# Value products ahead of both passes' score products in TensorE's order, in a kernel of two transformer layers

**Trace summary.** One profiled execution on the slowest core, in us unless ns is written; L12 is line 12 of the kernel. 1 busy time (PEld: TensorE's weight loads), 2 busy tenths in 40 slices (PEclk: granted clock), 3 DMA queues, 4 the chain that ended last, 5 costly groups with the idle time before them and its releaser, 6 DMA issues.

```text
span 1778.9 us, 33253 instructions
## 1 busy us (share of the span) xinstructions
PE 1725.3 (97%) x12974; PEld 1058.3 (59%) x12974; DVE 1043.4 (59%) x2240; ACT 806.0 (45%) x1657; POOL 893.8 (50%) x1315
## 2 busy tenths in 40 slices
PE   7999999999999989999999999989999999999998
PEld 3567778565666755333333333247777777777776
DVE  4675744272254368888888888525555544455445
ACT  2313231213243233677677777735555544445522
POOL 3353130044021260899999999925555544455412
PEclk8999999999999999999999999999999999999999
DMA  6100002114365479020232111000000000010001
GB/s 198 27 25 2 4 1 78 71 53 126 112 192 181 143 226 220 17 68 23 62 76 45 59 55 60 12 25 2 2 2 2 2 2 2 1 32 2 2 1 48
DMA packets 85030, 100.50 MB, mean 56 GB/s; under 512 B 11198, under 2 KB 69758, under 8 KB 84734
## 3 DMA queue, kind: packets, MB, share of 16 engines
q1 hardware_dynamic: 78618, 86.60, 17.0%
q0 software_dynamic: 3456, 9.44, 2.0%
q10 hardware_dynamic: 2800, 2.34, 0.4%
HBM read 70.31 MB, written 27.26 MB: 55 GB/s over the span
## 4 chain that ended last, share of the span: by engine, by line
PE 86%; DVE 6%; ACT 3%; DMA 2%; issue 2%; POOL 1%; SPq 0%; DVEq 0%; ACTq 0%; POOLq 0%
PE PS L1278 7%; PE PS L2082 7%; PE PS L2057 7%; PE PS L2462 6%; PE PS L1287 6%; PE PS L2042 6%; PE PS L2540 5%; PE PS L2517 5%; PE PS L2467 3%; PE PS L2501 3%; PE PS L614 3%; PE PS L2054 2%; PE PS L706 2%; PE PS L2547 2%; PE PS L565 2%
## 5 line engine op out<-in xcount | busy, mean ns | idle before, releaser
L2339 POOL TENSOR_TENSOR arena<-arena 128x512 f32<-128x512 f32 x327 | 404.5, 1280 | 27.7 <-ACT arena L2183 27.7
L2284 DVE CUSTOM_DVE_ANT_0 arena<-PS,arena 128x1024 bf16<-128x1024 f32 x256 | 306.9, 1222 | 64.8 <-PE PS L2042 59.0
L2744 POOL TENSOR_SCALAR arena<-arena 128x384 f32<-128x384 f32 (+1 forms) x256 | 142.8, 569 | 253.3 <-DVE arena L2653 253.3
L2183 ACT ACTIVATE arena<-PS 128x512 f32<-128x512 f32 x327 | 185.6, 599 | 70.8 <-PE PS L2057 70.8
L2625 ACT ACTIVATE arena<-arena 128x385 f32<-128x385 f32 (+1 forms) x256 | 151.4, 594 | 127.1 <-DVE arena L2662 127.1
L2057 PE MATMUL PS<-arena 108*128 108x512 bf16 x512 | 185.3, 383 | 7.3 <-DVE arena L2292 5.2
L2042 PE MATMUL PS<-arena 96*128 96x512 bf16 x512 | 153.2, 380 | 3.3 <-DVE arena L2248 1.7
L2662 DVE CUSTOM_DVE_ANT_0 arena<-PS,arena 128x384 f32<-128x384 f32 (+1 forms) x256 | 123.3, 538 | 53.4 <-PE PS L2504 39.9
L2082 PE MATMUL PS<-arena 128*17 128x512 f32 x1024 | 144.8, 598 | 0.1
L1278 PE MATMUL PS<-arena 128*128 128x512 f32 x320 | 142.3, 602 | 1.7 <-ACT arena L1432 1.0
L2057 PEld LDWEIGHTS PS<-arena 108*128 108x128 bf16 x512 | 48.8, 97 | 147.1 <-ACT arena L2183 60.9
(11 more groups left out here) (359 smaller groups left out, 3236.8 us busy)
## 6 DMA issues: line engine op xcount, KB each, us to landing
arena<-in_L_ffn_W SPq DMA_DIRECT2D x16, 1024.0 KB, 7.8
bias<-arena SPq DMA_DIRECT2D x8, 1024.0 KB, 6.3
arena<-bias SPq DMA_DIRECT2D x16, 512.0 KB, 3.3
parts<-arena SPq DMA_DIRECT2D x24, 256.0 KB, 3.6
arena<-parts SPq DMA_DIRECT2D x96, 64.0 KB, 2.4
arena<-parts SPq DMA_DIRECT2D x48, 128.0 KB, 5.0
ye<-arena SPq DMA_DIRECT2D x7, 512.0 KB, 3.0
ya<-arena SPq DMA_DIRECT2D x7, 512.0 KB, 4.7
```

Source lines behind the costliest of these rows:

```text
L2183: h = e.activation(Pt[n % 16], PS[:, i, :], ACT.Sigmoid, scale=-1.0)
L2284: e.tensor_tensor_reduce(junk[z % 2], ps, A4[:, t, :], 1.0, 3e38, ALU.add, ALU.min, mr[G % 2][:, z % 16:z % 16 + 1]).then_inc(s_ttr, 1)
L2339: e.tensor_tensor(Pt[n % 16], Pt[n % 16], W[G // 4 % 2][:, WI[k], :], ALU.mult).then_inc(s_wp, 1)
```

**Starting point.**

- time, median of 3: 1783.27 us (1780.37 to 1787.59)
- the profiled execution: 1780.69 us, span 1778.9 us
- PE busy: 1725.3 us (97%)
- DVE busy: 1043.4 us (59%)
- ACT busy: 806.0 us (45%)
- POOL busy: 893.8 us (50%)

**Reference program.**

```python
Q, K, V = (proj(Wq, bq), proj(Wk, bk), proj(Wv, bv))
lam = LAMBDA_MAX * jnp.exp(-ALPHA * u_prev.reshape(Bb))
use_sparse = lam >= SPARSE_THRESHOLD
scores = jnp.einsum('bhqd,bhkd->bhqk', Q, K) * scale
bias = lam[:, None, None, None] * prior_bias[None, None]
dense_out = jnp.einsum('bhqk,bhkd->bhqd', jax.nn.softmax(scores + bias, axis=-1), V)
...
out = jnp.where(use_sparse[:, None, None, None], sparse_out, dense_out)
...
x = x + _L0_attn_ref(_L0_cond_ref(x, ...), ...)
x = x + _L0_ffn_ref(_L0_cond2_ref(x, ...), ...)
x = x + _L1_attn_ref(_L1_cond_ref(x, ...), ...)   # _L1_cond_ref is the attention above
x = x + _L1_ffn_ref(_L1_cond2_ref(x, ...), ...)
```

**Change tried.** In TensorE's program of the loop the call of `values` moves from behind the second tile's score product to ahead of the first tile's. The other engines' programs are as before.

```diff
             if s == 2:
                 prepared(w, range(4, 7))
             tiles = again(s)
+            if summed(s):
+                values(*summed(s))
             if tiles:
                 score_t(tiles[0])
             if 10 <= s < LAG:
...
                 scores(s)
             if tiles:
                 score_t(tiles[1])
-            if summed(s):
-                values(*summed(s))
             if s in LATE:
                 prep(LATE[s])
             if mask_turn(s):
```

**After the run.** New time over old: 1.0205, so slower.

The changed kernel takes 1819.00 us (median of 3, 1818.13 to 1821.84) against 1783.27 us: ratio 1.0205, 95% interval 1.0181 to 1.0229, so 35.7 us slower. The granted TensorE clock is the same (0.991 after, 0.993 before).

What follows compares the result with a forecast made beforehand. The prediction took GpSimd's work plus its supply gaps to set the pace. Sixteen group-first stalls of up to 0.9 us, 14 us at most, were halved to +7 us on 1783 us: 1790 us, range 1774 to 1806.

Steps and rivals of the forecast that it cites:

- the pace is GpSimd's work plus the gaps in its supply: Attention loop: GpSimd's weighting multiply takes 183.2 of 200 us; TensorE matters only through how far ahead it may run.
- only the value step's own waits move with it: TensorE's loop: moved value products carry their waits, before 9.3 us for GpSimd and 2.1 us for ScalarE's copy.
- the first step of a group stalls up to 0.9 us more for ScalarE's copy of its bank: First value step of each 16-unit group, asked a unit earlier: sixteen groups x 0.9 us, 14 us at most.
- GpSimd's queue covers half of it: Of the first steps' 14 us at most, GpSimd's queued tiles cover the rest, so half is taken: +7 us.
- asking with six instead of eight tiles issued is mostly harmless: Most value steps: GpSimd has queued tiles; the queue can run dry only where four TensorE-weighted tiles pass it.
- VectorE could get its scores with fewer gaps (the case for a faster kernel): Value products between score pairs save half of GpSimd's 8.1 us per 200 us: 1774 us; chance of over 0.5% faster 0.22.

Runs made afterwards that it cites:

- the stalls removed: Against the changed kernel: side operations directly behind the value step, bank copy one unit earlier, normalisation ahead of VectorE's bound; 1792.91 us against 1783.22 us, ratio 1.0056.

**Why the prediction was wrong.**

The forecast was 1790 us, +7 us, with 1774 to 1806 as its range; measured were 1819.0 us, +35.7 us. The side was right, with a chance of only 0.40 and for a reason that is the smaller part; the size was far off.

Two terms for what follows. The second pass's score tiles, and the side operations (mask transposes, row bounds, gathers, closings), share a ring of three PSUM banks. The tile of every fourth head in it is weighted by VectorE, which frees its bank late.

- **That the pace is GpSimd's work plus the gaps in its supply: right as a sum, not shown as the cause.** GpSimd's multiplies stayed (404.5 and 405.1 us), its idle time rose by 34.6 us, and the kernel by 35.7 us. As its work is fixed, this had to agree whichever engine sets the pace. Before, GpSimd never waited for ScalarE from 735 to 813 us, and TensorE's value products waited for it; at masks and closings it ran dry (1.2 to 3.2 us), so there it waited for TensorE's work. The Trainium skill says in "Perfetto Trace Analysis", section "Identifying the Most-Contended Engine", that matmul busy share is no good measure of how near TensorE is to its limit. The trace agrees: from 730 to 1130 us TensorE shows 398.6 of 400 us busy before the change, and 399.8 us in the kernel with the new order and the stalls removed, which is 10 us slower.
- **That only the value step's own waits move with it: wrong, and the main error.** The value products were also about 1 us of TensorE work between the fourth head's tile and the next taker of its bank. Moved ahead, they no longer cover VectorE's release of that bank. TensorE's idle time for VectorE's tile in the loop grew from 4.5 to 34.8 us: 23.1 us ahead of mask transposes, row bounds and closings (up to 0.9 us each), the rest ahead of score tiles. With only the 30 value steps moved that stand ahead of such a side operation, these waits came back (22.7 us) and the kernel lost 14 us. With 82 others moved, the waits stood at score tiles (27.1 us in 37 places, against 4.3 us in nine before) and the kernel again lost 14 us. The forecast had no term for this release.
- **That the first step of a group stalls up to 0.9 us more for ScalarE's copy of its bank: right; that GpSimd's queue covers half of it: open.** TensorE stood idle 9.8 us for it in 12 places (up to 1.0 us). The forecast's upper bound was 14 us and it took 7. With just those 16 steps moved the kernel lost 14 us, for 8.2 us of such idle time, so nothing seems covered; the shorter queue of these steps is in that number, and GpSimd ran dry by 0.86 us in groups where it had no gap before. But with all steps ahead and the side operations behind the value step, a copy one unit earlier took 12.3 us of this wait away and gave 3 us. The step of 1.71 us that the forecast read for this wait holds another one inside: the second half of its weight loads stood 0.55 us for GpSimd's tile.
- **That asking with six instead of eight tiles issued is mostly harmless: too low.** It was put at nothing. With both stalls removed and all steps still ahead, 10 us of loss were left, more than the whole forecast of 7 us, and GpSimd ran dry by 1.0 us in each group without masks or closings. Asking two units later as well took the kernel to 1773.8 us, 0.5% under the kernel before.
- **That VectorE could get its scores with fewer gaps (the case for a faster kernel): wrong.** Its idle time ahead of its bounds for TensorE's scores grew from 59.0 to 99.8 us.

The main cause, then, is stalls of TensorE that the old order covered: above all for VectorE's release of a ring bank (30 us more idle time), and for ScalarE's copy of the accumulation bank (9.8 us). With both removed, and the new order kept, 26 of the 36 us came back (1792.9 us against 1783.2 us). The rest is put down to the shorter queue of tiles ahead of GpSimd; that is argued from GpSimd's gaps and TensorE's longer waits for its tiles. The parts are not additive: the three subsets of steps lost 14 us each, 42 in all, against 36 for all together, and the two stalls were not removed one by one with all else fixed, so their shares within the 26 us are open. Two kernels in the order of before were not run: one with the value products two units later, and one with the moved side operations, the early copy and the early normalisation. If these help there too, a part of the 26 us is theirs and not the stalls'.

The Trainium skill, "Perfetto Trace Analysis", section "Optimization Strategy", tells to look for gaps on the engine that is to be made faster, and says that the same gap repeating, on the engine that should be saturated, can mean too few buffers for the next tile. The trace agrees for TensorE: the same wait of 0.84 to 0.90 us ahead of a row bound came in 12 places of the loop, and it was for a bank in a ring of three. No kernel with more banks was run. The repeating gap of 1.2 us on GpSimd, in groups without masks or closings, is not that ring's alone: it is 0.86 us with only the groups' first steps moved, absent with only the 30 steps ahead of a side operation moved, and 1.0 us with the stalls removed.

**What to carry to other kernels.**

Ahead of moving a block of work in an in-order engine, list not just what the block waits for but what it stood between: each buffer release whose latency it covered. In a ring, count from the slowest releaser to the next taker of that very bank, with the extra users in, since each shifts who takes it. Where a neighbouring engine has little slack, do not price a stall of its feeder at nothing: here 22 us of such idle time cost 14 us, and 18.2 us cost 20 us. A stall behind which the engine would wait for something else anyway costs less: 12.3 us gave 3 us.

**What was not expected.**

- A wait in such a ring moves more easily than it goes. With the side operations one unit later, behind that unit's two score tiles, the wait changed its place (27.2 us at the score tiles instead of at the side operations) and only 10 us came back. With them directly behind the value step, it was replaced by 18.2 us for the normalisation of a gathered group, and putting that ahead of VectorE's 1.2 us bound was worth 20 us (ratios 1.0167 and 1.0056 of the kernel before).
- Part of the value step's wait is not shown as idle time, as it lies between its own matmuls: records of 1.05 us stretch to 1.93 us in both kernels.
